# Cross-attention row maxima: one reduction over two heads in neighbouring banks

**Profiler page.** One profiled execution on the slowest core, in us unless ns is written; L12 is line 12 of the kernel. 1 busy time (PEld: TensorE's weight loads), 2 busy tenths in 40 slices (PEclk: granted clock), 3 DMA queues, 4 the chain that ended last, 5 costly groups with the idle time before them and its releaser, 6 DMA issues. The chain is left out here.

```text
span 1406.4 us, 24468 instructions
## 1 busy us (share of the span) xinstructions
PE 1231.0 (88%) x7660; PEld 778.1 (55%) x7660; DVE 956.7 (68%) x1904; ACT 653.3 (46%) x1553; POOL 436.2 (31%) x526
## 2 busy tenths in 40 slices
PE   7889899898897598989799879999897699999996
PEld 3445455455455473456445654466343588888884
DVE  6765774774782487868675968767782567767776
ACT  2541450550460275668366846666565233333331
POOL 4444443452551370025100620044000034343432
PEclk9899899899898699999899999999998699999999
DMA  8000000000000001000100010000000333233320
GB/s 308 16 1 0 15 0 0 15 0 0 0 0 24 20 2 48 2 2 2 49 1 2 2 49 2 1 1 1 1 2 0 107 103 125 105 105 109 121 98 30
DMA packets 19531, 51.65 MB, mean 37 GB/s; under 512 B 3629, under 2 KB 7597, under 8 KB 19311
## 3 DMA queue, kind: packets, MB, share of 16 engines
q1 hardware_dynamic: 15965, 39.49, 8.2%
q10 hardware_dynamic: 3474, 11.00, 2.1%
HBM read 49.16 MB, written 1.32 MB: 36 GB/s over the span
## 5 line engine op out<-in xcount | busy, mean ns | idle before, releaser
L1422 ACT ACTIVATE probs<-xscore 128x512 f32<-128x512 f32 (+1 forms) x416 | 225.2, 593 | 117.9 <-PE xscore L895 115.9
L1145 DVE TENSOR_REDUCE mx_part<-wide 128x1 f32<-128x448 f32 x352 | 198.1, 619 | 22.2 <-PE wide L862 21.3
L1609 PE MATMUL gate_up<-h_parts,w_parts 128*128 128x512 f32 x792 | 195.8, 397 | 3.8 <-DVE w_parts L1659 3.8
L1609 PEld LDWEIGHTS gate_up<-h_parts,w_parts 128*128 128x128 f32 x792 | 151.6, 192 | 38.3 <-issue 4.2
L1766 POOL TENSOR_TENSOR act_w<-prod,mix_w 128x512 f32<-128x512 f32 x66 | 107.3, 1626 | 191.9 <-DVE prod L1718 162.8
L895 PE MATMUL xscore<-qTx,kTx 128*128 128x256 bf16 (+1 forms) x832 | 138.0, 283 | 23.8 <-DVE qTx L1170 13.5
L915 PE MATMUL outs<-probs,v 128*32 128x256 f32 (+2 forms) x1792 | 144.4, 397 | 0.1
L521 ACT ACTIVATE probs<-score,negm 128x128 f32<-128x128 f32 (+1 forms) x256 | 103.7, 427 | 61.8 <-DVE negm L388 61.8
L472 POOL TENSOR_TENSOR probs<-probs,rden 128x512 f32<-128x512 f32 x64 | 92.5, 1466 | 127.8 <-DVE rden L402 127.8
L895 PEld LDWEIGHTS xscore<-qTx,kTx 128*128 128x128 bf16 (+1 forms) x832 | 63.7, 100 | 121.9 <-ACT probs L1422 81.5
L1802 ACT ACTIVATE th<-gate_up 128x512 f32<-128x512 f32 x66 | 39.5, 598 | 173.7 <-PE gate_up L1609 173.7
(11 more groups left out here) (179 smaller groups left out, 2030.6 us busy)
## 6 DMA issues: line engine op xcount, KB each, us to landing
mix_w<-mix_rows SPq DMA_DIRECT2D x33, 512.0 KB, 3.9
weights<-in_pairs SPq DMA_DIRECT2D x33, 384.0 KB, 4.1
ctxT<-in_ctxT SPq DMA_DIRECT2D x3, 1601.0 KB, 6.8
w_qkv<-in_qkv_wT ACTq DMA_DIRECT2D x3, 1024.0 KB, 9.9
w_out<-in_out_wT ACTq DMA_DIRECT2D x1, 2048.0 KB, 20.3
ctxT<-in_ctxT ACTq DMA_DIRECT2D x1, 1601.0 KB, 21.9
b_qkv<-in_qkv_b ACTq DMA_DIRECT2D x3, 512.0 KB, 10.9
xT<-in_xT SPq DMA_DIRECT2D x4, 256.0 KB, 2.8
```

The costliest lines, as they stand in the source:

```text
L1145: nc.vector.tensor_reduce(mx_part[:, q, e, c - 1:c] if c else mx[:, q, e, 0:1], max_bank(g, i)[:, 0:cols], AX_X, ALU.max).then_inc(mx_read ...
L1422: nc.scalar.activation(probs[0:n, m % 6, :, :].rearrange("p e t -> p (e t)"), score[pair][0:n, :], ACT.Exp).then_inc(exp_done, 1)
L1609: mm = nc.tensor.matmul(gate_up[:, c, s, :], w_parts[:, slot, w, lo:lo + P], h_parts[:, h, k, c * HALF:(c + 1) * HALF], start=(i == 0), st ...
```

**Starting point.**

- time, median of 3 runs: 1398.8 us (1393.97 to 1405.03)
- profiled execution: 1408.18 us, span 1406.4 us
- TensorE matmul busy: 1231.0 us (88%)
- VectorE busy: 956.7 us (68%)
- ScalarE busy: 653.3 us (46%)
- reductions of 448 columns out of `wide` (L1145): 352, mean 619 ns
- reductions of 257 columns out of `wide` (L1145): 80, mean 419 ns
- matmuls of the chunks (L862) into `wide`: 448, busy 107.6 us

**Task.**

```python
def attention(q, k, v, kv_mask=None):
    s = jnp.einsum('bqhd,bkhd->bhqk', q, k) * SCALE
    if kv_mask is not None:
        s = jnp.where(kv_mask[:, None, None, :], s, jnp.float32(-1000000000.0))
    p = jax.nn.softmax(s, axis=-1)        # subtracts the maximum of each row
    return jnp.einsum('bhqk,bkhd->bqhd', p, v)
...
img_x = attention(q, k_img, v_img)
txt_x = attention(q, k, v, kv_mask)
out = (txt_x + img_x).reshape(b, -1, DIM)
return out @ w_o.T + b_o
```

**Modification.** One instruction of VectorE reduces the chunks of two heads, which lie in two neighbouring banks, with a two-column output. A group now has 16 pairs in place of 32 chunks. TensorE does the same matmuls, two for each signal. The two score banks become one tensor of two banks, so that the early pairs can use them. A pair waits for the reduction two pairs earlier (one in the early part). The lead is two pairs, and what was put at certain chunks stands at the pairs nearest to them.

```diff
-    N_CH = UNITS * len(CHUNKS)
-    LEAD = 4
-    NORM_CHUNK = 14
+    PAIRS = UNITS // 2
+    N_CH = PAIRS * len(CHUNKS)
+    LEAD = 2
+    NORM_CHUNK = 7
...
-    EARLY, EARLY_STEP, PER_STEP = 2 * UNITS, K_TILES - 2, 2
-    I_PROJ, I_STATS, I_NORM, I_TURN = EARLY + 1, EARLY + 2, EARLY + 9, EARLY + 13
+    EARLY, EARLY_STEP = 2 * PAIRS, K_TILES - 2
+    I_PROJ, I_STATS, I_NORM, I_TURN = EARLY, EARLY + 1, EARLY + 4, EARLY + 6
...
-        score = [psum(f"xscore{i}", [P, 512]) for i in range(2)]
+        score = psum("xscore", [P, 2, 512])
...
-            return score[i % 2] if g == 0 and i < EARLY else wide[:, i % 4]
+            return score if g == 0 and i < EARLY else wide[:, 2 * (i % 2):2 * (i % 2) + 2]
...
-                pe.wait_ge(mx_ready, at(b, N_GROUPS * N_CH, max(g * N_CH + i + 1 - (2 if g == 0 and i < EARLY else 4), 0)))
-                nc.tensor.matmul(max_bank(g, i)[:, 0:cols], qT0[:, h, q * P:(q + 1) * P], kT[:, h, lo:lo + cols],
-                                 start=True, stop=True).then_inc(wide_done, 1)
+                pe.wait_ge(mx_ready, at(b, N_GROUPS * N_CH, max(g * N_CH + i + 1 - (1 if g == 0 and i < EARLY else 2), 0)))
+                for e in range(2):
+                    mm = nc.tensor.matmul(max_bank(g, i)[:, e, 0:cols], qT0[:, first + e, q * P:(q + 1) * P],
+                                          kT[:, first + e, lo:lo + cols], start=True, stop=True)
+                mm.then_inc(wide_done, 1)
...
-                nc.vector.tensor_reduce(mx_part[:, q, e, c - 1:c] if c else mx[:, q, e, 0:1], max_bank(g, i)[:, 0:cols],
+                nc.vector.tensor_reduce(mx_part[:, q, two, c - 1] if c else mx[:, q, two, 0], max_bank(g, i)[:, :, 0:cols],
                                         AX_X, ALU.max).then_inc(mx_ready, 1)
```

More of the change, by code:

```diff
@@ L710, in v_bank @@
         def v_bank(t):
-            return wide[:, t % 2] if t < V_EARLY else score[t % 2]
+            return wide[:, t % 2] if t < V_EARLY else score[:, t % 2]
         def late_values(i):
-            t, odd = divmod(i - EARLY, 2)
-            return range(V_EARLY + t, V_EARLY + t + 1) if not odd and V_EARLY + t < K_TILES else ()
-        assert V_EARLY % 2 == 0 and K_TILES - V_EARLY <= (N_CH - EARLY) // 2
+            t = V_EARLY + i - EARLY
+            return (t,) if t < K_TILES else ()
+        assert V_EARLY % 2 == 0 and K_TILES - V_EARLY <= N_CH - EARLY
         def max_bank(g, i):
-            return score[i % 2] if g == 0 and i < EARLY else wide[:, i % 4]
+            return score if g == 0 and i < EARLY else wide[:, 2 * (i % 2):2 * (i % 2) + 2]
         def early_chunks(step):
-            first = (step - EARLY_STEP) * PER_STEP
-            return range(max(first, 0), min(max(first + PER_STEP, 0), EARLY))
+            return (step - EARLY_STEP,) if EARLY_STEP <= step < EARLY_STEP + EARLY else ()
         N_C = 8
@@ L847, in max_chunk @@
             def max_chunk(b, g, i):
-                c, n = i // UNITS, i % UNITS
-                h, q, (lo, cols) = g * GH + n % GH, n // GH, CHUNKS[c]
+                c, n = i // PAIRS, i % PAIRS
+                q, first, (lo, cols) = n // 2, g * GH + 2 * (n % 2), CHUNKS[c]
                 if g == 0 and i == 0:
@@ L853, in max_chunk @@
                     pe.wait_ge(qT0_copied, at(b, 4, 4))
-                if g == 0 and i in (0, UNITS):
+                if g == 0 and i in (0, PAIRS):
                     tiles = -(-(CHUNKS[c][0] + CHUNKS[c][1]) // P)
@@ L894, in scores @@
                         j = 2 * pair + e
-                        mm = nc.tensor.matmul(score[pair][0:n, e * T:(e + 1) * T], kT[:, g * GH + j, t * P:t * P + n],
+                        mm = nc.tensor.matmul(score[0:n, pair, e * T:(e + 1) * T], kT[:, g * GH + j, t * P:t * P + n],
                                               qT[:, g % 2, j, :], start=True, stop=True)
@@ L1141, in maximum @@
             def maximum(b, g, i):
-                c, n = i // UNITS, i % UNITS
-                q, e, cols = n // GH, n % GH, CHUNKS[c][1]
+                c, n = i // PAIRS, i % PAIRS
+                q, two, cols = n // 2, slice(2 * (n % 2), 2 * (n % 2) + 2), CHUNKS[c][1]
                 dve.wait_ge(wide_done, at(b, N_GROUPS * N_CH, g * N_CH + i + 1))
-                nc.vector.tensor_reduce(mx_part[:, q, e, c - 1:c] if c else mx[:, q, e, 0:1], max_bank(g, i)[:, 0:cols],
+                nc.vector.tensor_reduce(mx_part[:, q, two, c - 1] if c else mx[:, q, two, 0], max_bank(g, i)[:, :, 0:cols],
                                         AX_X, ALU.max).then_inc(mx_ready, 1)
@@ L1421, in exponentials @@
                         act.wait_ge(pv_done, at(b, N_PV, max(g * K_TILES + t - 2, 0)))
-                    nc.scalar.activation(probs[0:n, m % 6, :, :].rearrange("p e t -> p (e t)"), score[pair][0:n, :],
+                    nc.scalar.activation(probs[0:n, m % 6, :, :].rearrange("p e t -> p (e t)"), score[0:n, pair, :],
                                          ACT.Exp).then_inc(exp_done, 1)
```

**Predicted.** TensorE's matmuls were taken to set the steps, with VectorE only just keeping up. Gains of -2.3 us, heads +3.6 us and waits behind the normalization +1.2 us summed to +2.5 us: 1401 us, between 1391 and 1413.

**Outcome.** The kernel now needs 0.86% more time.

The changed kernel takes 1416.6 us (median of 18 runs, 1409.55 to 1420.33) against 1406.21 us for the kernel before, run beside it (1393.97 to 1408.62, 18 runs). The ratio is 1.0086, with a 95% interval of 1.0067 to 1.0105. The ratio is that of the two mean times, 1416.0 and 1403.9 us; by the medians the difference is 10.4 us. The change makes the kernel 10 to 12 us slower, about 1% and clear of noise, and the time lies outside the predicted range.

The account below looks back on a forecast made before the run.

Parts of the forecast that it names:

- That TensorE sets the pace of the steps: Cross-attention groups beside the scores: 448-column matmuls on TensorE set the step, VectorE only just keeps up; most savings buy slack.
- about 23 had been reckoned: VectorE: 256 pairs were to save about 23 us of its time, at about 0.09 us of fixed cost.
- The head of the group: Twelve group heads: longer first reduction moves query copy and scores by 0.38 us; about 0.3 us survives each, +3.6 us.
- the waits behind the normalization: Mid-group, after the normalization: room for only two pairs ahead gives waits of 0.1 us or so, +1.2 us in all.
- the gains where VectorE comes last: Ends of batches' first groups (about 0.4 us, four times) and first batch's early maxima (8 x 0.09 us): together -2.3 us.
- The rival: Coarser hand-over makes TensorE wait about 0.5 us at four two-pair steps in twelve groups, +24 us; slower by over 1%: 0.09.

**Why the prediction was wrong.**

The prediction was 1401 us, 2.5 us more than the kernel before, with a range to 1413 us. Measured were 1416.6 us, 1.0086 of the kernel before. Part of the distance is the starting point: the prediction started from the median of three runs, 1398.8 us, and 18 runs gave 1406.21 us. The rest is the change itself, 10 to 12 us instead of 2.5.

The main cause: VectorE was not what limits the groups (before, no matmul of a chunk inside one of these groups waited for a reduction), so the cheaper reductions bought nothing, while the doubled unit of work put waits onto TensorE and ScalarE at two places. In the trace these are 0.38 us at the head of each of twelve groups (4.6 us; at two of the heads it is mixed with a longer wait at the batch loop's way back) and 0.46 us in the second half of eight of them (3.7 us). Moving the query copy ahead of the first reduction and the normalization one pair earlier, with all else of the change kept, took the kernel from 1.0086 back to 0.9995 of the time before. About 2 us of that return are a gain that the copy's move brings in the kernel before as well, so a smaller loss remains, 2.6 us, and is told below. The times "at equal clock" are medians after each run was carried to the same mean granted clock of TensorE, 0.946, at 11 us for each 0.01, the slope found over 23 runs of the kernel before.

- **That TensorE sets the pace of the steps: right.** A step still takes 1.49 us with two of the 448-column matmuls and 1.87 us with four wherever no wait falls into it, on the line of 1.49 and 1.68 us for two and three. VectorE's busy time fell by 17.3 us (956.7 to 939.4; about 23 had been reckoned, since the fixed cost saved back to back is nearer to 0.07 than to 0.09 us: (9.51 - 0.62)/16 = 0.556 us for one, (6.31 - 1.09)/5 = 1.044 us for a pair), and none of it is in the time.
- **The head of the group: mechanism right, size short.** The copy was expected 0.38 us later, and the wait of the scores grew by just that, 0.29 to 0.67 us. About 0.3 us a group was thought to survive, 3.6 us in all. All 0.38 us survived, since ScalarE had no slack to hide it: it had gone from its output copy straight to the exponentials, and now sat idle for 0.43 us between them. With the copy alone put first, the changed kernel took 1.0036 of the time before; the same move in the kernel before gave 0.9976, so about 2 us of the 6 are a gain of their own.
- **First failing step: the waits behind the normalization, put at 1.2 us in all.** They are 0.46 us in each of eight groups, 3.7 us. The prediction took the normalization's place as unchanged. It had moved: it stood behind the 15th of 32 chunks, the last of a step, and now stands behind the 16th, between the two pairs of a two-pair step. There its 0.95 us meets a ring in which only two pairs can be open. Put one pair earlier, into 0.88 us in which VectorE was idle anyway, every step returned to 1.49 or 1.87 us and the group to 23.51 from 23.95 us. Moved as late in the kernel before, with banks handed over one by one, it lengthened the group by 0.08 us only. So place and coarse hand-over cost together.
- **Second failing step, and the larger miss: the gains where VectorE comes last, put at 2.3 us, wrong in sign.** At the end of the first batch's first group the queries were turned at 532.08 instead of 532.23 us, but the first query copy came at 533.57 instead of 533.34 us: the longer reduction ahead of it ate the gain. In the third group of each of the first three batches the turn now waits 0.21 to 0.23 us for the written maxima, where it had not waited, and it comes 0.29 us later behind the last scores (1.68 us for 1.39). Between batches there was no gain either: from the normalization to the next query copy 29.74 us became 31.07 us, and 29.86 became 31.39 us. With both moves made, and against the kernel before with the copy first as well, the kernel of pairs still takes 2.6 us more at equal clock. So in the place of -2.3 us stands a loss of some 2.6 us, and with 4.6 at the heads and 3.7 behind the normalization that makes 10.9 us, against the 10 to 12 measured.
- **The rival, TensorE waiting 0.5 us at each of four two-pair steps, 1423 us: too much.** Without the normalization in its way the ring of two pairs is deep enough; only two steps a group were stretched, by 0.46 us together.

With two separate reductions in place of the one instruction, and the hand-over still by pairs, the kernel took 1.0101 of the time before: it is the pair as the unit of work and hand-over that costs, not the reading of two banks at once.

The Trainium skill, page "Perfetto Trace Analysis", section "Optimizing Scalar/DVE Operations", says that grouping "can improve throughput if the engine is saturated", and that where VectorE is not saturated but makes bubbles on other engines, breaking instructions up may let work end sooner. The trace agrees with the first half, since with VectorE 66 to 68% busy over the span the grouping gained nothing. Of the second half it shows the bubbles, which grew on TensorE from 0.29 to 0.67 us at the heads. But splitting the instruction alone, with the hand-over left by pairs, did not bring the time back (1.0101 of the time before); a different order of work did.

Where the 2.6 us that remain with both moves lie can be read from the traces, though no run tested it. VectorE's idle time where the batch loop goes back to its start is 4.75 and 4.74 us with pairs and 4.09 and 4.05 us without (both with the copy first), 1.3 us in all. The later turn in the third group is 0.29 us in three batches, 0.9 us, and the other groups are 0.07 us longer (22.97 against 22.90 us) eight times, 0.6 us. The change also moved other work in the stretch between batches to new places, and no run put that back. Why the idle time at the loop grows is open; the last section has its rows.

**What to carry to other kernels.**

Ask first whether the engine whose operations are fused comes last. Where it doesn't, as here, the doubled operation is a longer obstacle for whatever stands behind it in the queue, and a coarser unit for whoever waits for its buffers. When the unit of a loop changes, convert each position counted in that unit by the step in which it falls, and look at what stands directly behind the first, enlarged operation. A small and urgent operation (here a 0.68 us copy that TensorE and ScalarE both wait for) belongs ahead of a long one that nobody is waiting for.

**What was not expected of the hardware.**

**The granted clock differs between kernels that do the same matmuls.** All six runs of the changed kernel with the normalization one pair earlier had a mean granted clock of 0.940 to 0.944, while 18 runs of the changed kernel had 0.943 to 0.952. At 11 us for each 0.01 that hid the 3.6 us which its trace shows as saved. For differences of a few tenths of a per cent the times have to be read with the clock of each run beside them. In the two profiled executions it was lower from 1000 to 1025 us, 0.86 against 0.93, and from 1025 to 1100 us, 0.95 against 0.98. Why it was lower is open.

**The way back of the batch loop costs VectorE 4 to 5 us, and the change lengthened it.** Timelines at the start of the second batch; first the kernel before, then the changed one:

```profile
681.67 0.18 DVE L1163 COPY q_stack<-m_parts 128x48 bf16<-128x48 bf16 x1
...
685.71 0.43 DVE L1145 TENSOR_REDUCE mx<-wide 128x1 f32<-128x257 f32 x1 [3.86 <-issue]
```

```profile
685.72 0.18 DVE L1165 COPY q_stack<-m_parts 128x48 bf16<-128x48 bf16 x1
...
690.69 0.69 DVE L1147 TENSOR_REDUCE mx<-wide 128x2 f32<-128x514 f32 x1 [4.79 <-issue]
```

VectorE waits for no other engine there; the last batch, which is not reached by a jump, has no such gap (0.82 us behind a matmul, and 0.94 us in the changed kernel). The next context (1601 KB) is loaded at the same moment: its load was issued 3.65 us ahead of VectorE's last instruction of the batch before the change (678.02 us) and 2.88 us ahead of it after (682.84 us), and GpSimd's wait for it ends at 685.04 and at 689.87 us, each time shortly before VectorE goes on. The load alone does not make the gap. The loop's first pass, which no jump back leads to, also starts with such a load under way; in the kernel before it was issued at 529.14 us, and GpSimd's wait for it ends at 536.27 us. There VectorE was idle for 0.82 us only:

```profile
533.00 0.42 DVE L1145 TENSOR_REDUCE mx<-wide 128x1 f32<-128x257 f32 x1 [0.82 <-PE wide L862]
```

The last batch has neither jump nor load. So the gap is seen only where a jump back and a load meet. That VectorE's instructions come behind that load is argued from these times; no run took the load away, and none had a jump without it.
